# The passage from the preparation to the first tile: query bias ahead of the last signs, projection taken out ahead of the normalisation, constants by GpSimd

## What was changed

In the preparation the two `query_bias` groups are formed ahead of the last eight sign groups instead of behind them. In iteration 0 ScalarE normalises x after it has taken out the projection (before: ahead of it); later iterations keep their order. The four memsets of constants move from the end of VectorE's iteration 0 to GpSimd, behind the scale of the first norm; VectorE waits for them at the start of iteration 1, and TensorE waits for them ahead of `key_scores` of iteration 1 instead of ahead of its first instruction.

```diff
--- before.py
+++ after.py
@@ -171,8 +171,8 @@
             groups = [("m", i) for i in range(T)]
             groups += [("bk_col", 0), ("gate", 0), ("small", 0), ("low", 0), ("low", 1), ("b", 0), ("b", 1)]
             groups += [("m", 8), ("m", 9)] + [("sign", i) for i in range(T)]
-            groups += [("m", i) for i in range(10, 16)] + [("sign", i) for i in range(T, 2 * T)]
-            groups += [("query_bias", 0), ("query_bias", 1)]
+            groups += [("m", i) for i in range(10, 16)] + [("query_bias", 0), ("query_bias", 1)]
+            groups += [("sign", i) for i in range(T, 2 * T)]
 
             def evicted_by_dve(n):
                 return sum(kind != "sign" for kind, i in groups[:n])
@@ -689,6 +689,13 @@
 
             @block.gpsimd
             def _(pool):
+                def constants():
+                    nc.gpsimd.memset(k_l1[0:DQK, :].bitcast(F32), 0.0).then_inc(const_made, 1)
+                    nc.gpsimd.memset(q_m[0:DQK, :].bitcast(F32), 0.0).then_inc(const_made, 1)
+                    nc.gpsimd.memset(route3[:, :].bitcast(F32), 0.0).then_inc(const_made, 1)
+                    pool.wait_ge(const_made, 3)
+                    nc.gpsimd.memset(k_l1[0:T, :].bitcast(F32), 1.0).then_inc(const_made, 1)
+
                 def norm_scale(i, b):
 
                     pool.wait_ge(var_ready[i], nth(1, b, 1))
@@ -708,6 +715,8 @@
                         norm_scale(2, c)
                     if prepare:
                         norm_scale(0, b)
+                    if prepare and not attend:
+                        constants()
                     if chain:
                         norm_scale(3, c)
                     if attend:
@@ -801,7 +810,7 @@
                             act.wait_ge(attnT_done, nth(1, c - 1, 1))
                             nc.scalar.activation(attn[:, :], shared[0][:, 0:P], ACT.Exp, bias=r_bias[:, :], scale=SCALE1,
                                                  accum_out=r_sum[1][:, :]).then_inc(attn_ready, 1)
-                        if prepare and s == 6:
+                        if prepare and attend and s == 6:
                             normalize(0, b, xn, xn)
                         if chain and s == 6:
                             act.wait_ge(attnT_done, nth(1, c, 1))
@@ -814,6 +823,8 @@
                                                  bias=bqk_col[0:DQK, :]).then_inc(q_hi_ready, 1)
                             nc.scalar.activation(k_hh[DQK:P, half(h)], scores[0][DQK:P, half(h)], ACT.Identity,
                                                  bias=bqk_col[DQK:P, :]).then_inc(k_hi_ready, 1)
+                    if prepare and not attend:
+                        normalize(0, b, xn, xn)
                     if prepare:
                         act.wait_ge(cT_done, nth(2, b, 1))
                         act.wait_ge(kw_unit_done, nth(16, b - 1, 16))
@@ -850,14 +861,6 @@
 
             @block.vector
             def _(dve):
-                def constants():
-                    nc.vector.memset(k_l1[0:DQK, :].bitcast(F32), 0.0).then_inc(const_made, 1)
-                    nc.vector.memset(q_m[0:DQK, :].bitcast(F32), 0.0).then_inc(const_made, 1)
-                    nc.vector.memset(route3[:, :].bitcast(F32), 0.0).then_inc(const_made, 1)
-                    dve.wait_ge(const_made, 3)
-                    nc.vector.memset(k_l1[0:T, :].bitcast(F32), 1.0).then_inc(const_made, 1)
-                    dve.wait_ge(const_made, 4)
-
                 def statistics_first(i, b, src):
 
                     dve.wait_ge(shift_ready[i], nth(1, b - 1, 1))
@@ -941,6 +944,8 @@
                     b, a, c = k, k - 1, k - 2
                     if chain:
                         dve_chain.begin(c)
+                    if attend and not chain:
+                        dve.wait_ge(const_made, 4)
                     if chain and not attend:
                         dve.wait_ge(xnT_done[3], nth(2, c - 1, 2))
                         second_half(1, c, xn_1, x1)
@@ -1120,9 +1125,6 @@
                             nc.vector.scalar_tensor_tensor(result[:, half(h)], shared[h][:, :], r_inv[2][:, :], res[:, half(h)],
                                                            ALU.mult, ALU.add).then_inc(out_ready, 1)
                         dve_chain.end()
-                    if prepare and not attend:
-                        constants()
-
                 iterations(dve, body)
 
 
@@ -1223,8 +1225,6 @@
                 def body(k, prepare, attend, chain):
                     b, a, c = k, k - 1, k - 2
                     last_chain = chain and not attend
-                    if attend and not chain:
-                        pe.wait_ge(const_made, 4)
                     for t in range(T):
                         if attend:
                             query_scores(a, t)
@@ -1287,6 +1287,8 @@
                         pe.wait_ge(y_hi_ready, nth(2, c, 1))
                         pe.wait_ge(oscale_ready, nth(2, c, 1))
                         feed_forward(0, range(0, 4))
+                    if attend and not chain:
+                        pe.wait_ge(const_made, 4)
                     if attend:
                         key_scores(a, 0)
                         key_scores(a, 1)
```

## The computation

```python
def _L0_xattn_ref(x, init, Wq, bq, Wk, bk, Wv, bv):    # B, C, T = (4, 128, 1024), DQK = 64
    q = jnp.einsum('dc,bct->btd', Wq, init) + bq
    k = jnp.einsum('dc,bct->bdt', Wk, init) + bk[None, :, None]
    R = jnp.einsum('btd,bds->bts', q, k)
    attention = jax.nn.softmax(R, axis=-1)
    v = jnp.einsum('oc,bct->bto', Wv, x) + bv
    out = jnp.einsum('bts,bsc->bct', attention, v)
...
    wb = ste_sign(weight)
    out = xf * in_scale @ wb.T * out_scale + bias
...
    Q = jnp.einsum('btx,dx->btd', text, Wq) + bq
    K = jnp.einsum('bpx,dx->bpd', features, Wk) + bk
    scores = jnp.einsum('btd,bpd->btp', Q, K) * scale
    attn = jax.nn.softmax(scores, axis=-1)
    attended = jnp.einsum('btp,bpd->btd', attn, features)
...
x = x + _L0_xattn_ref(_layernorm(x, axis=-1), ctx_4096, ...)
x = x + _L0_ffn_ref(_layernorm(x, axis=-1), ...)
x = x + _L1_xattn_ref(_layernorm(x, axis=-1), ctx_4096, ...)
x = x + _L1_ffn_ref(_layernorm(x, axis=-1), ...)
```

## Baseline

| | before |
|---|---|
| median of 3 runs | 2157.5 us |
| profiled execution | 2157.11 us |
| its span | 2154.9 us |
| PE busy | 2125.2 us (99%) |
| DVE busy | 1855.1 us (86%) |
| ACT busy | 1159.6 us (54%) |
| POOL busy | 260.2 us (12%) |
| share of the chain that ended last | PE 91%, DVE 1%, ACT 1% |

### Profiler output for the unedited kernel

One profiled execution on the slowest core, in us unless ns is written; L12 is line 12 of the kernel. 1 busy time (PEld: TensorE's weight loads), 2 busy tenths in 40 slices (PEclk: granted clock), 3 DMA queues, 4 the chain that ended last, 5 costly groups with the idle time before them and its releaser, 6 DMA issues.

```text
span 2154.9 us, 35721 instructions
## 1 busy us (share of the span) xinstructions
PE 2125.2 (99%) x11503; PEld 1668.6 (77%) x11503; DVE 1855.1 (86%) x3102; ACT 1159.6 (54%) x1721; POOL 260.2 (12%) x302
## 2 busy tenths in 40 slices
PE   9979999999999999999999999999999999999998
PEld 7857777778777777787777778777777787777777
DVE  9268899888889998888898988888998888898984
ACT  4145555655555565555555655555566555555651
POOL 0001111111111111111111111101110111111100
PEclk9999999999999999999999999999999999999999
DMA  6344333333433323334343333443323334343310
GB/s 220 139 156 127 118 124 98 96 129 119 136 123 130 110 89 112 127 127 136 117 127 102 97 122 124 129 135 118 112 94 105 127 127 136 117 134 101 96 50 30
DMA packets 110874, 254.03 MB, mean 118 GB/s; under 512 B 12976, under 2 KB 14272, under 8 KB 110848
## 3 DMA queue, kind: packets, MB, share of 16 engines
q1 hardware_dynamic: 110848, 253.69, 36.5%
HBM read 215.89 MB, written 20.97 MB: 110 GB/s over the span
## 4 chain that ended last, share of the span: by engine, by line
PE 91%; DVE 1%; ACT 1%; issue 0%; POOL 0%; DVEq 0%; POOLq 0%; ACTq 0%
PE acc L1213 17%; PE shared L1142 7%; PE scores L1162 6%; PE acc L1173 6%; PE shared L1187 6%; PE acc L1176 6%; PE acc L1174 6%; PE shared L1188 5%; PE scores L1202 5%; PE scores L1201 5%; PE shared L1394 3%; PE shared L1320 3%; PE scores L1148 2%; PE scores L1343 2%; PE scores L1350 1%; PE shared L1263 1%
## 5 line engine op out<-in xcount | busy, mean ns | idle before, releaser
L1005 DVE TENSOR_TENSOR p_lo<-prob,p_hi 128x1024 fp32r<-128x1024 f32 x256 | 312.1, 1219 | 103.7 <-ACT p_hi L791 85.9
L784 ACT ACTIVATE prob<-scores 128x1024 f32<-128x1024 f32 x256 | 260.7, 1018 | 236.6 <-PE scores L1202 185.3
L882 DVE TENSOR_REDUCE neg_max<-scores 128x1 f32<-128x1024 f32 x256 | 306.7, 1218 | 42.2 <-PE scores L1162 40.8
L697 POOL TENSOR_TENSOR rstd<-var_eps,minus_half 128x1 f32<-128x1 f32 x128 | 126.0, 984 | 1747.7 <-DVE var_eps L872 1747.7
L791 ACT ACTIVATE p_hi<-prob 128x1024 fp32r<-128x1024 f32 x256 | 271.4, 1060 | 42.7 <-PE acc L1213 38.5
L1173 PE MATMUL acc<-m_hi,cT_hi 128*128 128x512 f32 x512 | 217.3, 424 | 3.6 <-DVE cT_lo L1071 2.7
L1187 PE MATMUL shared<-signT,y_hi 128*128 128x512 f32 x512 | 205.5, 401 | 0.0
L1176 PE MATMUL acc<-m_ring,cT_hi 128*128 128x512 f32 x512 | 202.9, 396 | 0.0
L1201 PE MATMUL scores<-q_hl,k_hh 128*128 128x512 f32 x512 | 201.1, 393 | 1.8 <-DVE q_m L987 1.4
L1174 PE MATMUL acc<-m_hi,cT_lo 128*128 128x512 f32 x512 | 202.3, 395 | 0.0
L1202 PE MATMUL scores<-q_m,k_l 128*128 128x512 f32 x512 | 202.1, 395 | 0.0
(11 more groups left out here) (222 smaller groups left out, 4214.4 us busy)
## 6 DMA issues: line engine op xcount, KB each, us to landing
m_ring<-m_low SPq DMA_DIRECT2D x512, 256.0 KB, 3.1
c_in<-in_ctx SPq DMA_DIRECT2D x32, 512.0 KB, 3.3
xn<-in_x SPq DMA_DIRECT2D x32, 512.0 KB, 4.1
x<-in_x SPq DMA_DIRECT2D x32, 512.0 KB, 3.2
c_val<-in_ctx SPq DMA_DIRECT2D x32, 512.0 KB, 3.7
out_x<-oscale SPq DMA_DIRECT2D x32, 512.0 KB, 3.0
q_m<-q_hl SPq DMA_DIRECT2D x32, 256.0 KB, 3.1
k_hh<-k_hh SPq DMA_DIRECT2D x32, 256.0 KB, 3.5
```

The lines of the kernel that those rows point to most:

```text
L882: nc.vector.tensor_reduce(neg_max[:, t:t + 1], scores[t % 2][:, :], AX_X, ALU.max, negate=True).then_inc(row_max, 1)
L1005: nc.vector.tensor_tensor(p_lo[s % 2][:, :], prob[s % 2][:, :], p_hi[s % 2][:, :].bitcast(F32), ALU.subtract).then_inc(p_lo_ready, 1)
```

## Timing with the edit

The kernel needs nearly the same time, 0.16% less.

The changed kernel takes 2152.86 us in the median of 20 runs (2149.63 to 2156.15) beside 2156.35 us of the kernel before in 20 runs (2153.01 to 2157.84). The ratio is 0.9984 with a 95% interval of 0.9978 to 0.9991: 3.5 us less, with 1.9 to 4.7 us held open by the interval (2156.35 times its ends). The forecast was 6.0 us less. In per cent the gain is 0.16, with 0.09 to 0.22 held open.

A forecast was written before the change was run, and what follows sets the result against it. TensorE was taken to bound nearly the whole kernel (99% busy), except the passage into the first tile, where it waits in order. Earlier scores 4.7 plus regained clock 1.3 made 6.0 us less: 2151.5 us, range 2149.5 to 2154.0.

The forecast's parts named there:

- a gain of over 0.2%: Whole kernel: the outcome faster by over 0.2%, given a chance of 0.85.
- a change within 0.2%: Whole kernel: the outcome within 0.2% of the kernel before, given a chance of 0.13.
- TensorE waits in order in the passage, and what it wins there reaches the end: From preparation to first tile: TensorE waits in order, so a microsecond saved there should reach the kernel's end.
- The constants leave the path: 3.1 us: Before the first key scores: with constants on GpSimd, TensorE's 3.1 us wait for VectorE's last setting goes.
- the fear that the two engines slow each other: Part of the slower way (2158.5 us; slower got 0.02): GpSimd's settings slow VectorE's remainders beside them.
- The projection first: 1.5 us earlier: Ahead of the key products: values come a microsecond later, but evictions of cT and v about 1.5 us earlier.
- The query bias first: 0.1 us won: At the barrier ending the preparation: a last ScalarE sign replaces the copy ending at 115.96 us, winning 0.1 us.
- The first key scores come 4.7 us earlier: Start of the first tile's scores: 1.5 + 3.1 + 0.1 = 4.7 us earlier, near 126.5 instead of 131.21.
- With the idle gap gone the low clock goes, and 1.3 us come back: First scores to turned maxima, 13.7 us: about 1.6 read as the low clock's price, 1.3 us expected back.
- this low clock ahead of the key products: Slower way: late values and doubled halves idle TensorE, low clock stays through the first stretch; 2158.5 us, slower 0.02.
- The copies of the doubled halves allow little more than 4.7 us: Before the first scores: copies stand behind 2 MB of low parts on full DMA engines, allowing little more than 4.7 us.

## Looking back

### Why the prediction was right in its direction and too large in its size

The forecast was 2151.5 us, 6.0 us less than before; measured were 2152.86 us, 3.5 us less than the kernel before beside it (1.9 to 4.7). The main cause of the gain is that TensorE's wait for the constants went: with the four memsets moved from VectorE to GpSimd alone, the stretch from the first projection product to the turned maxima of the first tile fell from 28.38 to 25.29 us, by 3.1 us, and the kernel took 2153.32 us beside 2156.73. The new order of the projection added 1.56 us to that (25.29 to 23.73).

The forecast time is nearer than the forecast gain, and that is luck. 2151.5 was counted from 2157.5 us, the median of three executions of the kernel before; twenty gave 2156.35. Taken from 2157.5, the measured gain of 3.5 us would have given 2154.0, the upper end of the stated range. The forecast also gave 0.85 to a gain of over 0.2% and 0.13 to a change within 0.2%; the measured 0.16% is the second case, and the interval (0.09 to 0.22%) leaves the first only just open.

- *TensorE waits in order in the passage, and what it wins there reaches the end.* Right up to the last tile. From the first tile's turned maxima to the last tile's took 1916.89 us before and 1916.96 after. The stretch behind it varies by 4 us from one profile to the next, as told below.
- *The constants leave the path: 3.1 us.* Right against the profile that the forecast was made from, as above. Against the profile of the kernel with only the query bias moved, which runs the same instructions here and took 27.07 us for this stretch, it is 1.8 us. GpSimd's memsets of 64 x 1024 took 0.94 us each beside 0.91 on VectorE, and the last was done six microseconds before the scores. VectorE's query remainders beside them took 0.74 us as before, so the fear that the two engines slow each other did not come true. The Trainium skill, in "SBUF — State Buffer", section "SBUF: two separate sides", tells that VectorE and GpSimd share one pair of ports, which some operations lock; the trace shows no such block here.
- *The projection first: 1.5 us earlier.* Right. Alone it brought the first scores 1.4 us forward (14.77 to 13.41 us behind the first projection product) and the turned maxima 1.1 us (28.38 to 27.27); with the constants gone it brought the turned maxima 1.56 us forward.
- *The query bias first: 0.1 us won.* Wrong in sign. Alone it lengthened the stretch from the preparation's last product of query and key weights to the first projection product behind the barrier from 6.58 to 6.86 us. TensorE's work was the same, but its last group is now a sign, and ScalarE's eight signs end 1.01 us behind TensorE, where VectorE's last copy had ended 0.73 us behind it.
- *The first key scores come 4.7 us earlier.* This step failed, and it is the largest miss: counted from TensorE's first instruction behind that last product they came 3.0 us earlier. 0.4 us of the difference is the query bias. The other 1.3 us went to the low clock (granted 0.50, 1.2 of 2.4 GHz) ahead of the scores, for which the sum had no term: TensorE idled 2.4 us for the normalisation that the new order puts later, and from the first value product to the first scores it then took 6.27 us, beside 4.92 in the kernel in which 18 transposes of the identity kept it busy in that gap and the copies of the doubled halves (DMA copies of the queries and keys to the other 64 partitions) were issued behind four loads of the ring instead of eight. There the clock stayed full in the whole passage, and the first scores came 10.19 instead of 11.53 us behind the first projection product.
- *With the idle gap gone the low clock goes, and 1.3 us come back.* The stretch behind the first scores did fall from 13.61 us (the forecast read it as 13.7) to 12.20, by 1.4 us. But the low clock had only moved ahead of the scores, where it cost 1.3 us, so in sum the clock gave next to nothing. The forecast named this low clock ahead of the key products, but only as the way to a slower kernel; it came at the price above, and with a full clock behind the scores.
- *The copies of the doubled halves allow little more than 4.7 us.* Wrong: they allowed less. The forecast needs the first scores 10.2 us behind the first projection product, and in the changed kernel the copy of the keys landed 11.3 us behind it: issued earlier, it took 6.8 us to land instead of 3.7, and 4.9 with four of the eight loads behind it. The low clock held the scores until 11.5 us, so with the copies alone put ahead of four loads they still started at 11.5; in the kernel with TensorE kept busy alone they did bind, with a wait of 1.8 us, and the low clock came behind that wait.

Added up, 3.1 us for the constants and 1.56 for the projection order, which both have the price and the return of the clock in them, less 0.3 lost at the barrier make 4.4 us, which the two profiles show (4.65 - 0.26); the interval holds it. That the times show 3.5 us may come from executions of the kernel before in which the low clock cost nothing; against the profile with 27.07 us the change wins 3.3 us in the passage and 3.1 with the barrier. The record doesn't show which is the more frequent. With TensorE kept busy and the copies early the passage took 22.40 us, 6.0 us less than before, as much as the forecast had for the whole.

The gain of the kernel kept busy with early copies over the changed one (1.3 us of passage) is shown in one profile of each; timed against the same kernel before, 0.9976 (0.9966 to 0.9986) and 0.9984 (0.9978 to 0.9991) overlap. Nor is the 2.4 us gap followed by the low clock each time: with the new order of the projection alone TensorE idled as long, and its clock stayed full up to the scores. Whether a mean over many executions of the changed kernel pays the full 1.3 us is open.

### What to carry to other kernels

When a gap in TensorE's work is closed upstream, look where the next gap opens: an order that lets one engine run ahead may hold TensorE longer at another place, and the low clock then falls on work that is on the path. Give a regained clock no credit until every gap near it is accounted for. Before counting on an earlier start, see when the transfers that it needs will land, as the loads ahead of them do not move with it. Before a barrier, count the tail of the engine that takes the last results out, not only the work ahead of it; and judge a change of a few microseconds by stretches between events of the trace, since executions of one kernel lie further apart than that.

### What was not expected of the hardware

The place where the low clock falls is not fixed by the program alone. The kernel before and the one with only the query bias moved run the same instructions from the first projection product on and reach the first scores after 14.77 and 14.75 us, yet the low clock covered the first scores in one (131 to 134 us) and the key products in the other (127 to 130 us), where it cost nothing since VectorE's constants were still being set: the passage took 28.38 and 27.07 us. The Trainium skill, in "TensorE: Matmul & The Clock Gate", section "What's actually happening", says of a kernel's start that the same kernel meets a different number of matmuls at the low clock from run to run. These two traces show the like 120 us into a kernel, at the size of 1.3 us.

The drain of the last two tiles does the same and is the larger source of scatter. From the last tile's turned maxima to the end took 91.2 us in the two profiles in which the clock stayed full from there to 2144 us (the projection order alone; kept busy with early copies), 93.0 to 93.9 us in the four with one low stretch, and 95.3 us in the two with two: 4 us between executions whose instructions there are the same, against 3.5 us for the whole change. Of the 3.6 us between the spans of the changed kernel (2150.1) and the one kept busy with early copies (2146.5), 1.3 are the passage and 2.7 the drain (93.91 against 91.19); 0.3 were lost ahead of the passage and 0.1 in the loop.
